# First two blocks gather raw rows of x, and each gather waits for the one eight before it, in a graph-attention kernel

### What does this kernel compute?

```python
h = maximum(layernorm(x), 0)                      # [12500, 128]
Q, K = h @ W_Q.T, h @ W_K.T
score = sum(Q[dst] * K[src], -1) / sqrt(128) * exp(-edge_weight)
# per destination: keep the 16 best scores, softmax over them -> alpha, 0 elsewhere
agg = segment_sum(alpha * (h[src] @ W_msg.T), dst)
out = x + relu(h @ W_self.T + agg)
```

### What does the change do?

Blocks 0 and 1 gather rows of x instead of H, and are normalised in their buffers: statistics on VectorE (`raw_stats`), scale, shift and relu on ScalarE (`raw_apply`). Block 2 is the first that waits for H. The negated scan finds a minimum, so that the slot comes out of VectorE's last instruction. GpSimd's share of the normalisation goes to VectorE (3 rows of a chunk) and ScalarE (one more row). Sources and edge weights load ahead of x, the weight matrices later; three META rows are written from ScalarE's queue; the row of destinations is written but no longer loaded. Eight semaphores take the gathers in turn, and each gather waits for the one eight before it; the optional tiles 16 and 17 are gathered first, and the count of them is signalled ahead of tile 5. The diff, cut:

```diff
--- before.py
+++ after.py
-    HALF = 8
+    AHEAD = 8
     CH = [16, 16, 16, 14, 14, 12, 10]
     NCH = len(CH)
     C0 = [sum(CH[:c]) for c in range(NCH + 1)]
-    RBC = 3
-    CP = [4, 4, 4, 4, 4, 4, 3]
+    RBC = 1
+    RAW = 2
+    CP = [3, 3, 3, 3, 3, 3, 2]
...
+        def landed(eng, b, t):
+            if b >= 0:
+                k = t % AHEAD
+                eng.wait_ge(s_gp[k], 16 * ((1 if k < 2 else 2) * b + t // AHEAD + (0 if k == 1 else 1)))
...
+            eng.dma_start(srci, src2).then_inc(s_src, 16)
+            eng.dma_start(ewt[:, :], ew2).then_inc(s_ew, 16)
...
-                if c == 0:
-                    eng.dma_start(ewt[:, :], ew2).then_inc(s_ew, 16)
-                    eng.dma_start(srci, src2).then_inc(s_src, 16)
-                    for k, wt in enumerate((w_q, w_k, w_self, w_msg)):
-                        eng.dma_start(wts[:, k, :], wt).then_inc(s_w, 16)
...
-                for k in range(4):
+                for k in (0, 2, 3):
...
+            VS.wait(eng, "cp")
+            eng.wait_ge(s_mt, 48)
+            VS.wait(eng, "mr0")
+            meta(0)
...
+                if c == 0:
                     meta(1)
-
-            AS.wait(eng, "dec")
-            spread(0)
-            spread(1)
-            meta(2)
-            meta(3)
+                    for k, wt in enumerate((w_q, w_k, w_self, w_msg)):
+                        eng.dma_start(wts[:, k, :], wt).then_inc(s_w, 16)
+                if c == NCH - 2:
+                    AS.wait(eng, "dec")
+                    eng.wait_ge(s_md, 16)
+                    spread(0)
+                    spread(1)
+            eng.dma_start(META[1, 0:M].rearrange("(p r) -> p r", r=RUN), rawd[:, 1:]).then_inc(s_late, 16)
...
             eng.wait_ge(s_ht, 16 * nht)
             load_h(0)
             load_h(1)
             load_h(2)
+            eng.wait_ge(s_late, 48)
+            meta(2)
+            meta(3)
             spread(2)
...
-            VS.wait(eng, "stt")
-            IO.mark(eng.tensor_tensor(stt[:, :], eid, stt[:, :], ALU.subtract), "slot")
-            for c in range(NCH):
-                VS.wait(eng, f"nmr{c}")
-                for r in range(C0[c], C0[c] + CP[c]):
-                    last = eng.tensor_scalar(X[:, r, :], X[:, r, :], rstd[:, r:r + 1], nmr[:, r:r + 1], ALU.mult, ALU.add)
-                IO.mark(last, f"n{c}")
-                IO.wait(eng, f"n{c}")
-                rows = X[:, C0[c]:C0[c] + CP[c], :]
-                IO.mark(eng.tensor_scalar(rows, rows, 0.0, None, ALU.max), f"h{c}")
...
-            eng.wait_ge(s_ht, 16 * nht)
-
-            def gather(b, t, landed):
+
+            def gather(b, t, signal):
                 q = b % 4
                 return eng.indirect_dma_start(
-                    out=Et[q][:, t * 128:(t + 1) * 128], out_offset=None, in_=H,
-                    in_offset=bass.IndirectOffsetOnAxis(ap=idx[b % 3][:, t:t + 1], axis=0)).then_inc(landed, 16)
+                    out=Et[q][:, t * 128:(t + 1) * 128], out_offset=None, in_=x if b < RAW else H,
+                    in_offset=bass.IndirectOffsetOnAxis(ap=idx[b % 3][:, t:t + 1], axis=0)).then_inc(signal, 16)
 
             total = eng.alloc_register("total")
             eng.reg_mov(total, 0)
@@ -609,29 +592,28 @@
             for b in range(B):
                 VA.wait(eng, b, "idx")
                 PM.wait(eng, b - 4, "agg3")
-                if b == 2:
+                if b == RAW:
+                    eng.wait_ge(s_ht, 16 * nht)
                     VS.wait(eng, "zero2")
                 AC.wait(eng, b - 4, "cp")
-                for t in range(1 if b else 0, HALF - 1):
-                    gather(b, t, s_gp[0])
-                    if t == 2 and b > 0:
-                        eng.wait_ge(s_g[0], total)
-                        eng.sem_inc(s_er, 1)
-                gather(b, HALF - 1, s_gl)
-                eng.wait_ge(s_gp[0], but_last(b, 0))
-                for t in range(HALF, SURE - 1):
-                    gather(b, t, s_gp[1])
-                gather(b, SURE - 1, s_g[0])
-                eng.reg_add(total, total, 16)
                 for t in range(SURE, T):
                     with eng.If(n > (t - 1) * 128):
-                        gather(b, t, s_g[0])
+                        gather(b, t, s_g)
                         eng.reg_add(total, total, 16)
+                eng.reg_add(total, total, 16)
+                for t in range(1 if b else 0, SURE):
+                    if t in (AHEAD, AHEAD + 1) and b > 0:
+                        landed(eng, b - 1, t)
+                    elif t >= AHEAD and t != AHEAD + 1:
+                        landed(eng, b, t - AHEAD)
+                    elif t < AHEAD and t != 1:
+                        landed(eng, b - 1, t + AHEAD)
+                    if t == 5:
+                        eng.wait_ge(s_g, total)
+                        eng.sem_inc(s_er, 1)
+                    gather(b, t, s_g if t == 1 else s_gp[t % AHEAD])
                 if b + 1 < B:
                     n = edges_of(b + 1)
-                eng.wait_ge(s_gp[1], but_last(b, 1))
-            eng.wait_ge(s_g[0], total)
-            eng.sem_inc(s_er, 1)
             walk, general = relay(eng, "Pool")
...
-            VS.mark(eng.tensor_tensor(neq, neq, eid, ALU.mult), "val")
+            VS.mark(eng.scalar_tensor_tensor(neq, neq, -1.0, eid, ALU.mult, ALU.mult), "val")
             VS.wait(eng, "val")
-            VS.mark(eng.tensor_tensor_scan(stt[:, :], neq, neq, 0.0, ALU.max, ALU.max), "scan")
+            VS.mark(eng.tensor_tensor_scan(stt[:, :], neq, neq, 0.0, ALU.min, ALU.min), "scan")
...
-            VS.mark(eng.tensor_scalar(stt[:, :], stt[:, :], carry[:, 0:1], None, ALU.max), "stt")
+            VS.mark(eng.scalar_tensor_tensor(stt[:, :], stt[:, :], carry[:, 0:1], eid, ALU.min, ALU.add), "slot")
...
+                for r in range(a, a + CP[c]):
+                    last = eng.tensor_scalar(X[:, r, :], X[:, r, :], rstd[:, r:r + 1], nmr[:, r:r + 1], ALU.mult, ALU.add)
+                VS.mark(last, f"n{c}")
+                VS.wait(eng, f"n{c}")
+                rows = X[:, a:a + CP[c], :]
+                VS.mark(eng.tensor_scalar(rows, rows, 0.0, None, ALU.max), f"h{c}")
...
+                if c == RBC + 1:
+                    run(prep_meta(0))
+                if c == RBC + 3:
+                    run(prep_meta(1))
...
+            def raw_stats(b):
+                f = 1 if b else 0
+                for t in range(AHEAD, SURE):
+                    landed(eng, b, t)
+                eng.wait_ge(s_er, b + 1)
+                for t in range(f, T):
+                    last = eng.bn_stats(rst6[:, b, t, :], Et[b][:, t * 128:(t + 1) * 128])
+                VS.mark(last, f"rbn{b}")
...
+                if b < RAW:
+                    AS.wait(eng, f"raw{b}")
                 for g in range(5):
-                    if g < 2:
-                        eng.wait_ge(s_gp[0], but_last(b, 0))
-                        eng.wait_ge(s_gl, 16 * (b + 1))
-                    elif g == 2:
-                        eng.wait_ge(s_gp[1], but_last(b, 1))
-                    else:
+                    if g == 0:
                         eng.wait_ge(s_er, b + 1)
+                    for t in range(max(g0[g], 0 if b == 0 else 2), min(g0[g] + GG[g], SURE)):
+                        if t != 1:
+                            landed(eng, b, t)
...
-            run(prep_meta(0))
-            run(prep_meta(1))
-            run(rest_of_g(0), nodes_of(0))
-            run(rest_of_g(1), nodes_of(1))
             eng.wait_ge(s_ht, 16 * nht)
             eng.memset(Et[2][:, 16 * 128:], 0.0)
             VS.mark(eng.memset(Et[3][:, 16 * 128:], 0.0), "zero2")
+            raw_stats(0)
+            run(rest_of_g(0), nodes_of(0))
+            run(rest_of_g(1), nodes_of(1))
+            raw_stats(1)
...
+            def put(row, tile):
+                eng.dma_start(META[row, 0:M].rearrange("(p r) -> p r", r=RUN), tile).then_inc(s_mt, 16)
+
             VS.wait(eng, "mr0")
+            eng.wait_ge(s_src, 16)
+            AS.mark(eng.activation(srcf, srci, ACT.Copy), "srcf")
+            AS.wait(eng, "srcf")
+            put(0, srcf)
+            VS.wait(eng, "rawd")
+            AS.mark(eng.activation(dst16[:, :], rawd[:, 1:], ACT.Copy), "d16")
+            AS.wait(eng, "d16")
+            eng.dma_start(D16[0, 0:M].rearrange("(p r) -> p r", r=RUN), dst16[:, :]).then_inc(s_md, 16)
             eng.wait_ge(s_ew, 16)
             AS.mark(eng.activation(dec, ewt[:, :], ACT.Exp, bias=zc[0:NR, :], scale=-1.0), "dec")
-            VS.wait(eng, "rawd")
-            AS.mark(eng.activation(dst16[:, :], rawd[:, 1:], ACT.Copy), "d16")
-            eng.wait_ge(s_src, 16)
-            AS.mark(eng.activation(srcf, srci, ACT.Copy), "srcf")
-            PS.wait(eng, "A")
-            AS.mark(eng.activation(A[:, :], pB, ACT.Copy, scale=SCALE), "A")
-            PS.wait(eng, "WmT")
-            AS.mark(eng.activation(WsT[:, :], pA, ACT.Copy), "WsT")
```

(139 more changed lines are left out.)

### What does the profiler show before the change?

One profiled execution on the slowest core, in us unless ns is written; L12 is line 12 of the kernel. 1 busy time (PEld: TensorE's weight loads), 2 busy tenths in 40 slices (PEclk: granted clock), 3 DMA queues, 4 the chain that ended last, 5 costly groups with the idle time before them and its releaser, 6 DMA issues.

```text
span 2236.4 us, 46326 instructions
## 1 busy us (share of the span) xinstructions
PE 1455.0 (65%) x15212; PEld 1344.9 (60%) x15213; DVE 1455.1 (65%) x4913; ACT 1022.9 (46%) x3179; POOL 1517.1 (68%) x1614
## 2 busy tenths in 40 slices
PE   0056676676676766776676766676766667667665
PEld 0046676666666666675566665576666657656655
DVE  4356676666676677667576666677667667666764
ACT  2434454454454454454454444454444444445443
POOL 2376777776676677776677776777777776777771
PEclk9988878887888788879887888888888997898987
DMA  7533333333333333333333333333332332333320
GB/s 181 202 93 91 93 84 92 96 86 89 92 84 90 94 83 93 95 85 89 93 83 91 95 85 87 94 87 90 94 96 79 95 96 80 93 95 83 93 69 22
DMA packets 118627, 207.44 MB, mean 93 GB/s; under 512 B 32423, under 2 KB 77635, under 8 KB 117613
## 3 DMA queue, kind: packets, MB, share of 16 engines
q0 software_dynamic: 50192, 103.42, 18.2%
q1 hardware_dynamic: 68190, 101.02, 14.1%
HBM read 187.87 MB, written 16.44 MB: 91 GB/s over the span
## 4 chain that ended last, share of the span: by engine, by line
POOL 49%; issue 25%; DMA 18%; POOLq 5%; SPq 1%; DVE 1%; PE 1%; ACT 0%; DVEq 0%
POOL E L596 25%; POOL X L596 24%; DMA X<-H_table,idx 8%; DMA E<-H_table,idx 7%; POOLq L604 2%; POOLq L605 2%; DMA wts<-in_L_gnn_W_msg 1%; DMA META_table<-stt 1%; PE pU L1097 1%; DVE st L682 0%; POOLq L625 0%; POOLq L627 0%; POOLq L24 0%; SPq L474 0%; SPq L497 0%
## 5 line engine op out<-in xcount | busy, mean ns | idle before, releaser
L596 POOL DMA_INDIRECT E<-H_table,idx x782 | 741.8, 949 | 324.3 <-issue 242.2
L596 POOL DMA_INDIRECT X<-H_table,idx x782 | 742.1, 949 | 304.8 <-issue 210.6
L958 ACT ACTIVATE OT<-pT 128x512 bf16<-128x512 f32 (+1 forms) x500 | 275.0, 550 | 628.0 <-PE pT L1072 619.0
L983 ACT ACTIVATE X<-OT,w 128x125 f32<-128x125 bf16 x1792 | 530.0, 386 | 40.7 <-DVE w L863 39.5
L1072 PE MATMUL pT<-identb,O 125*128 125x128 bf16 x1800 | 225.3, 256 | 394.5 <-DVE X L780 385.7
L1072 PEld LDWEIGHTS pT<-identb,O 125*128 125x128 bf16 x1800 | 147.4, 114 | 442.1 <-issue 406.1
L1061 PE MATMUL pG<-G,O 125*128 125x128 bf16 x3600 | 345.5, 265 | 0.0
L1061 PEld LDWEIGHTS pG<-G,O 125*128 125x128 bf16 x3600 | 307.1, 124 | 0.0
L785 DVE TENSOR_REDUCE s<-X 128x8 f32<-128x1024 f32 x200 | 268.8, 1344 | 0.0
L1097 PE MATMUL pU<-X 128*128 128x125 f32 x1800 | 236.7, 289 | 12.1 <-ACT X L983 10.6
L1097 PE MATMUL pU<-X,E 128*128 128x125 f32 x1800 | 234.6, 288 | 9.1 <-ACT X L983 9.0
(11 more groups left out here) (169 smaller groups left out, 2034.9 us busy)
## 6 DMA issues: line engine op xcount, KB each, us to landing
rawi<-D_table SPq DMA_DIRECT2D x50, 576.0 KB
ewt<-D_table SPq DMA_DIRECT2D x50, 576.0 KB
E<-H_table,idx POOLq DMA_INDIRECT x782
X<-H_table,idx POOLq DMA_INDIRECT x782
MR<-META_table SPq DMA_DIRECT2D x400, 9.0 KB
hb<-H_table SPq DMA_DIRECT2D x100, 62.5 KB
xb<-in_x SPq DMA_DIRECT2D x100, 62.5 KB
out<-ob SPq DMA_DIRECT2D x100, 62.5 KB
```

Source lines behind the costliest of these rows:

```text
L596: return eng.indirect_dma_start(out=Et[q][:, t * 128:(t + 1) * 128], out_offset=None, in_=H, in_offset=bass.IndirectOffsetOnAxis(ap=idx[b ...
L958: AT.mark(eng.activation(OT[b % 3][:, q0[g]:q0[g] + GQ[g], :].rearrange("p t n -> p (t n)"), pT[:, 0:GQ[g] * 128], ACT.Copy), b, f"T{g}")
L983: last = eng.activation(weighted(c)[:, t * 128:t * 128 + NB], OT[c % 3][:, t, 0:NB], ACT.Copy, scale=w[:, t:t + 1])
```

### How long did it take before?

| what | value |
|---|---|
| time, median of 3 runs | 2233.81 us (2227.84 to 2236.42) |
| profiled execution: time, span | 2238.28 us, 2236.4 us |
| PE, DVE, ACT, POOL busy | 1455.0, 1455.1, 1022.9, 1517.1 us |
| mean granted TensorE clock | 0.846 |
| chain that ended last | POOL 49%, issue 25%, DMA 18%, POOLq 5% |
| gathers (indirect DMAs into E and X) | 1564, 949 ns each on POOL |

### What did the forecast say?

GpSimd's issue of gathers was taken as the bound: block 2's first gather at 127 us, plus 98 blocks x 15.64 gathers x 1.25 us (1916), plus a 43 us tail, gave 2086 us, range 2062 to 2130.

### Did it help?

The kernel now needs 5.4% less time.

The kernel after takes 2112.74 us (median of 4 runs, 2110.77 to 2114.08) against 2233.41 us for the kernel before (4 runs): a ratio of 0.9462, 95% interval 0.9441 to 0.9482, some 120 us less. The forecast was 2086 us with a range of 2062 to 2130 us.

What follows compares the result with a forecast made beforehand.

Steps and rivals of the forecast that it cites:

- The bound: GpSimd's issue of gathers bounds the kernel from 108.6 us on: pitch 1.334 us, about 1.25 us without pauses for landed data.
- Why the window removes them: GpSimd's gather loop: with eight open, each waits for one issued 10 us earlier, so nearly all 115 to 135 us go.
- The extra waits are hidden: GpSimd's gather loop: the added waits ahead of gathers should hide in the usual 0.30 us gap.
- The strongest way to the slower side: Gather waits not hidden: 0.12 us or more per pitch, 188 us; with late block 2 about 2270 us; slower given 0.04.
- The pitch in the sum: Gathers from block 2 on: 98 blocks x 15.64 gathers x 1.25 us, 1916 us.
- Block 2's first gather: Start of block 2, which needs all of H and its indices: about 127 us, against 150.1 before.
- the edge data: At the start, slot scan's carry and slot row, issued at 63.1 us and landing 22.8 us later, both leave the path.
- the very first gather: First gather of the kernel, on GpSimd: expected near 65 us, against 108.6 us before.
- H was taken as complete near 106 us: At the start, all of H, which block 2 needs, stored near 106 us by the old trace.
- the way from H to block 2's indices: Between complete H and block 2's first gather, indices coming behind block 0's preparation on TensorE and VectorE: 21 us.
- The tail: After the last gather, to the kernel's end: 43 us.
- The gain of 23 us at block 2: Block 2's first gather moves from 150.1 to about 127 us: 23 us gained, not the first gather's 43.

### Why was the prediction right, and where its terms were off?

**The bound: right.** The prediction said that GpSimd's issue of gathers sets the time, at a pitch of 1.334 us, of which 1.25 us is the gather with its usual gap and the rest pauses for landed data. The main cause of the measured 120 us is that these pauses are gone. GpSimd's waits for landed gathers fell from 206 with 176.4 us to 9 with 2.7 us, the pitch from 1.334 to 1.259 us over 1532 gathers, 115 us. On a chip where the kernel before took 2235.7 us, the new gather order alone in the old kernel took 2123.2 us (ratio 0.9486), and the new start with the old gather loop put back took 2234.9 us (ratio 0.9991). The two take the change apart, and the pauses have nearly all of it. The some 10 us of the start appear only once the pauses are gone, and they come through the raw rows, the rows of x that blocks 0 and 1 gather before H is complete: with these two blocks gathered from H and the rest of the new start kept, the time was 2124.2 us.

**Why the window removes them: right.** The forecast was that with eight gathers open each waits for one issued 10 us ago, while data land about 3 us after an issue. In the kernel after they land 2.6 us after the start of the gather in the median, 19 of 20 within 4.3 us. The old loop waited three times a block for a gather two to four back, which had started 2.5 to 5 us before the next was due, and so paid what was left of its landing: 36 us in all where it was two back, 53 us where it was three back, 30 us at the end of the blocks. With every wait moved to about four back the pitch was 1.274 us, and most of the 0.015 us above the eight lay in the 78 waits that reached only three back (19.7 us). "DMA: Bandwidth & Descriptors" in the Trainium skill, section "Why a DMA increments its semaphore by 16 and not by 1", says why a depth needs that many semaphores: 16 engines count on one semaphore, so an earlier transfer's target can be met by a later one's first engines, and each open transfer should have its own. No run here shows that failure.

**The extra waits are hidden: right.** The strongest way to the slower side was a wait ahead of every gather that adds 0.12 us. The gap between gathers stayed at 0.30 us with them, as the timeline shows. No row gave the 0.12 us, and the sum behind that way was off too: 0.12 us over 1532 steps on top of 2086 us already makes 2270 us, without the late block 2 that it also named.

**The pitch in the sum: small miss.** The sum took 98 x 15.64 x 1.25 = 1916 us from block 2's first gather to the last; measured were 1928.4 us, 12 us more. The step that failed was rounding the pitch down to its usual value: 0.009 us is left, in part at the wait ahead of tile 5.

**Block 2's first gather: the larger miss.** It was put at 127 us and came at 143.5 us, 16.5 us late. Three assumptions failed. First, the edge data: the slot row was expected to leave the path. It was issued at 39.5 us, 24 us earlier than before, but took 34.4 us to land where it had taken 22.8. So the very first gather, expected near 65 us, came at 78.4 us. VectorE, which has block 0's indices in its order in the midst of the normalisation, waited 14.8 us for them, and SyncE sent the first rows of H at 75.3 us, 12 us later than before. Second, H was taken as complete near 106 us, as before; it was complete at 114.9 us, 8.9 us of the miss. Third, the way from H to block 2's indices, taken as 21 us, took 28.6 us, the other 7.6 us. The load of block 0's nodes landed only at 123.0 us, and ScalarE was busy with the raw rows of block 0 (7.0 us from 120.9 us) before it could turn to them; then came block 1's statistics on VectorE, 3.4 us from 133.1 us. How these share the 7.6 us was not measured; with block 2's indices made ahead of them its first gather came at 117.4 us.

**The tail: small.** After the last gather 43 us were taken, 39.8 us measured. The three misses together, 16.5 + 12.4 - 3.2 = 25.7 us, are the difference between 2086 us and the profiled span of 2111.7 us.

**The gain of 23 us at block 2: wrong in size, and in kind.** It was 6.6 us. The prediction let block 2's start pass into the end one for one. Where the start moves because all of it moves, as when the raw rows are left out, that held: 12.5 us later at block 2 and 11.5 us in time. Where only block 2's indices were made early, its gathers began 26 us sooner and the last one 8.5 us sooner, since GpSimd then stood idle for 20 us for the indices of block 3. The time of 2106.6 us against 2112.7 us is at the edge of what the intervals tell apart.

### What carries over to other kernels?

When an engine issues many transfers in a row, do not let it wait for one of the last few: take the landing time from the trace, counted from the start of the issue and with its late cases (here a median of 2.6 us, 19 of 20 within 4.3), divide by the pitch (1.25 us), and wait for a transfer older than that. Here two and three back cost time, four back hardly any, and eight back left room for the stragglers. A pause of less than a microsecond on a bounding queue looks harmless in a list of waits, but some two of them in each of 100 blocks were 5% of the time. An earlier first transfer is worth only what the first block behind all the start's conditions gains, and a start moved for one block can be taken back by the next block's inputs, as here by 20 us; moving those too was not tried.

### What did the runs show of the hardware?

The stretches of the kernel after while the edge data go out (us, busy time and count of each engine, granted clock, share of the DMA engines, GB/s):

```profile
28.00:40.00 12.00, 0.00 (x0) 0.00 (x0) 0.00 (x0) 1.69 (x2) 0.00 (x0) 1.00 0.86 245
40.00:44.00 4.00, 0.00 (x0) 0.00 (x0) 1.45 (x8) 1.22 (x1) 0.00 (x0) 1.00 0.32 134
44.00:66.00 22.00, 0.59 (x2) 0.09 (x2) 16.70 (x81) 11.07 (x29) 0.00 (x0) 1.00 0.32 130
```

The queues of SyncE (q1) and ScalarE (q10) in the last of these stretches (packets, MB, share of the 16 engines):

```profile
q1 hardware_dynamic: 273, 1.46, 16.0%
q10 hardware_dynamic: 297, 1.40, 15.6%
```

From 40 to 66 us the DMA engines are busy 0.32 of their time and move 130 GB/s, while the slot row is awaited; in the kernel before 44 to 68 us shows the same 0.32 and 127 GB/s. ScalarE's queue has the rows of edge data, which have 125 partitions. SyncE's has what is left of x, whose parts have 112 partitions and stand behind loads of 125. The Trainium skill, "DMA: Bandwidth & Descriptors", section "Why a DMA increments its semaphore by 16 and not by 1", says that such a transfer uses the largest number of engines up to 16 that divides its outer size on both sides. For 125 that is 5 of 16, a share of 0.31 as an estimate from that rule, and the trace agrees with 0.32. That half of the bytes come from x would fit if its last packets wait on the same five engines, which the profile does not show engine by engine. Rows split another way were not tried.

The same gather in a loop with pauses and in one without takes the same 0.944 or 0.945 us of GpSimd with the same 0.30 us gap, and the semaphore waits before it cost nothing visible once they are met.
